# A graph attention step on VectorE: one product over four heads, the carry in two operations, and TensorE as collector of the gathers' landings

## What was changed

VectorE's work in an attention step goes from 25 instructions to 16. The four products (one per head) become one instruction over all four heads. The carry of the last step's sums into this step, four fused multiply-adds of 65 elements behind the products, becomes one multiplication of 260 elements into a small tile ahead of the product, and one addition of 260 elements into PSUM behind it. VectorE no longer waits for the six gather semaphores itself: TensorE waits for them and raises one semaphore `s_landed` with a nop, for which VectorE waits. The four scans of 845 elements stay, and stay where they were between the small operations. In the feed-forward stage five semaphores for the loads of `own` become two that count.

```diff
...
+        carry = lastd[:, :, :].rearrange("p j q -> p (j q)")[:, 0:SUMS].rearrange("p (h f) -> p h f", h=H)
...
             def logit_sum(k):
                 u = k % R
-                gathered(dve, k)
+                dve.wait_ge(s_landed, k + 1)
...
                 ch.wait(done["fw"])
-
-                wait_count(dve, s_rows, k - R + 1)
...
+            def carried(k):
+                dve.wait_ge(s_w, k + 1)
+                wait_count(dve, s_sums, scanned(k))
+                if k:
+                    v.tensor_tensor(carry, RS[:, (k - 1) % 2, :, :, T - 1],
+                                    decay[:, k % R, :].unsqueeze(2).to_broadcast([P, H, HR]), ALU.mult)
+
             def messages(k):
-                u = k % R
-                dve.wait_ge(s_w, k + 1)
-                for h in range(H):
-
-                    wait_count(dve, s_sums, H * (k - 1) + h + 1)
-                    w = by_head(ps_w)[:, h, 1:L].unsqueeze(2).to_broadcast([P, T, HR])
-                    last = v.tensor_tensor(ps_m[:, h, :, :].rearrange("p f t -> p t f"), G[:, u, :, h * HR:(h + 1) * HR], w, ALU.mult)
-                ch.add(last)
+                w = by_head(ps_w)[:, :, 1:L].rearrange("p h t -> p t h").unsqueeze(3).to_broadcast([P, T, H, HR])
+                ch.add(v.tensor_tensor(ps_m.rearrange("p h f t -> p t h f"), G[:, k % R, :, 0:SUMS].rearrange("p t (h f) -> p t h f", h=H),
+                                       w, ALU.mult))
                 done["msg"] = ch.mark()
 
             def carry_in(k):
                 ch.wait(done["msg"])
-                dve.wait_ge(s_sums, H * k)
-                for h in range(H):
-                    first = ps_m[:, h, :, 0:1]
-                    last = v.scalar_tensor_tensor(out=first, in0=RS[:, (k - 1) % 2, h, :, T - 1:T], scalar=decay[:, k % R, h:h + 1],
-                                                  in1=first, op0=ALU.mult, op1=ALU.add)
-                ch.add(last)
-                done["msg"] = ch.mark()
...
+                if k:
+                    first = ps_m[:, :, :, 0]
+                    ch.add(v.tensor_tensor(first, first, carry, ALU.add))
+                    done["msg"] = ch.mark()
...
             for k in range(STEPS):
+                sums = 0 < k <= LATE
                 logit_sum(k)
-                sums = 0 < k <= LATE
-                if sums and k > 1:
+                if sums:
                     carry_in(k - 1)
-                for h, stage in enumerate((logit_leaky, max_forward, max_backward, below_max)):
-                    stage(k)
+                logit_leaky(k)
+                for i, stage in enumerate((max_forward, max_backward, below_max, None)):
                     if sums:
-                        sums_of(k - 1, h)
+                        sums_of(k - 1, i)
+                    if stage:
+                        stage(k)
+                carried(k)
                 messages(k)
...
+        def tensor_attend(pe):
+            for k in range(STEPS):
+                gathered(pe, k)
+                pe.nop(nofuse=True).then_inc(s_landed, 1)
...
-        s_own = [sem(f"s_own{b}") for b in range(NF)]
+        s_own = [sem(f"s_own{n}") for n in range(2)]
...
```

More of the change, by code:

```diff
@@ L510, in attention @@
         s_sums = sem("s_sums")
+        s_landed = sem("s_landed")
         s_datt = sem("s_datt")
@@ L529, in by_head, with scans, scanned @@
             return ap.rearrange("p (h l) -> p h l", l=L)
+        def scans(k):
+            return H
+        def scanned(k):
+            return sum(scans(n) for n in range(k))
         def gathered(eng, k):
@@ L969, in carry_in, with sums_of @@
                 ch.wait(done["msg"])
-                dve.wait_ge(s_sums, H * k)
-                for h in range(H):
-                    first = ps_m[:, h, :, 0:1]
-                    last = v.scalar_tensor_tensor(out=first, in0=RS[:, (k - 1) % 2, h, :, T - 1:T], scalar=decay[:, k % R, h:h + 1],
-                                                  in1=first, op0=ALU.mult, op1=ALU.add)
-                ch.add(last)
-                done["msg"] = ch.mark()
-            def sums_of(k, h):
-                if h == 0:
+                if k:
+                    first = ps_m[:, :, :, 0]
+                    ch.add(v.tensor_tensor(first, first, carry, ALU.add))
+                    done["msg"] = ch.mark()
+            def sums_of(k, i):
+                n = H // scans(k)
+                if i == 0:
                     ch.wait(done["msg"])
                     wait_count(dve, s_rows, k - 1)
-                v.tensor_tensor_scan(RS[:, k % 2, h, :, :].rearrange("p f t -> p (f t)"), keep[:, k % 2, :, :].rearrange("p f t -> p (f t)"),
-                                     ps_m[:, h, :, :].rearrange("p f t -> p (f t)"), 0.0, ALU.mult, ALU.add).then_inc(s_sums, 1)
+                v.tensor_tensor_scan(RS[:, k % 2, i * n:(i + 1) * n, :, :].rearrange("p h f t -> p (h f t)"),
+                                     keep[:, k % 2, :, :].rearrange("p f t -> p (f t)"),
+                                     ps_m[:, i * n:(i + 1) * n, :, :].rearrange("p h f t -> p (h f t)"),
+                                     0.0, ALU.mult, ALU.add).then_inc(s_sums, 1)
             for k in range(STEPS):
+                sums = 0 < k <= LATE
                 logit_sum(k)
-                sums = 0 < k <= LATE
-                if sums and k > 1:
+                if sums:
                     carry_in(k - 1)
-                for h, stage in enumerate((logit_leaky, max_forward, max_backward, below_max)):
-                    stage(k)
+                logit_leaky(k)
+                for i, stage in enumerate((max_forward, max_backward, below_max, None)):
                     if sums:
-                        sums_of(k - 1, h)
+                        sums_of(k - 1, i)
+                    if stage:
+                        stage(k)
+                carried(k)
                 messages(k)
@@ L998, in vector_attend @@
                     carry_in(k)
-                    for h in range(H):
-                        sums_of(k, h)
+                    for i in range(scans(k)):
+                        sums_of(k, i)
         def tensor_prepare(pe):
@@ L1134, in tensor @@
             tensor_prepare(pe)
+            tensor_attend(pe)
             tensor_fix(pe)
@@ L1220, in own_rows @@
                 t0, t1 = FT[b:b + 2]
-                sp.dma_start(own[:, b % 2, 0:t1 - t0, :], haug.rearrange("(p i) c -> p i c", i=NT)[:, t0:t1, :]).then_inc(s_own[b], 16)
+                sp.dma_start(own[:, b % 2, 0:t1 - t0, :], haug.rearrange("(p i) c -> p i c", i=NT)[:, t0:t1, :]).then_inc(s_own[b % 2], 16)
             def send(q):
@@ L1290, in own_tile @@
                 if i == 0:
-                    pool.wait_ge(s_own[b], 16)
+                    pool.wait_ge(s_own[b % 2], 16 * (b // 2 + 1))
                     pool.wait_ge(s_part, b + 1)
@@ L1350, in own_tile @@
                 if i == 0:
-                    act.wait_ge(s_own[b], 16)
+                    act.wait_ge(s_own[b % 2], 16 * (b // 2 + 1))
                     act.wait_ge(s_part, b + 1)
@@ L1532, in all_weighted @@
                 ch.add(gathered(b, 0, n))
-                dve.wait_ge(s_own[b], 16)
+                dve.wait_ge(s_own[b % 2], 16 * (b // 2 + 1))
                 own_rows(b, OWN_ACT[b], n).then_inc(s_scaled, 1)
```

## The computation

```python
def _gat_forward(x, edge_index, W, att_src, att_dst, bias):     # N = 6250 nodes, 206,250 edges sorted by dst, 4 heads of 64
    h = (x @ W).reshape(n, HEADS, HID)
    a_src = jnp.einsum('nhf,hf->nh', h, att_src)
    a_dst = jnp.einsum('nhf,hf->nh', h, att_dst)
    e = jax.nn.leaky_relu(a_src[src] + a_dst[dst], NEG_SLOPE)
    m = jax.ops.segment_max(e, dst, num_segments=n)
    num = jnp.exp(e - m[dst])
    denom = jax.ops.segment_sum(num, dst, num_segments=n)
    alpha = num / denom[dst]
    msg = alpha[:, :, None] * h[src]
    out = jax.ops.segment_sum(msg, dst, num_segments=n)
    return jax.nn.relu(out.reshape(n, HEADS * HID) + bias)

def step(h, _):                                                 # 30 times, on 6250 rows of 256
    h = h + 0.01 * jnp.tanh(h)
    h = h * jax.nn.sigmoid(h)
    h = _layernorm(h, ln_w, ln_b)
    return (jnp.einsum('bsc,dc->bsd', h, W) + b, None)

x = x + _L0_gnn_ref(_layernorm(x), edge_index, ...)
x = x + _L0_ffn_ref(_layernorm(x)[None], ...)[0]
```

## Baseline

| | |
|---|---|
| time, median of 3 runs | 3748.71 us (3747.95 to 3753.78) |
| profiled execution | 3756.26 us, span 3754.4 us |
| VectorE busy | 3044.2 us (81%), 7257 instructions |
| GpSimd busy | 2998.6 us (80%), 2871 instructions |
| ScalarE busy | 2423.7 us (65%) |
| TensorE busy | 1542.9 us (41%) |

### Profiler output for the unedited kernel

How to read it: one execution, slowest core, us unless ns; L and a number is a source line. 1 busy time by engine, 2 the same in 40 slices (tenths; PEclk the granted TensorE clock), 3 DMA queues, 4 the chain that set the end, 5 groups by cost and what they waited for, 6 DMA issues and landing times.

```text
span 3754.4 us, 38964 instructions
## 1 busy us (share of the span) xinstructions
PE 1542.9 (41%) x7562; PEld 1325.8 (35%) x7562; DVE 3044.2 (81%) x7257; ACT 2423.7 (65%) x3681; POOL 2998.6 (80%) x2871
## 2 busy tenths in 40 slices
PE   2400000000000000000000028999999999999998
PEld 1300000000000000000000027888888888888887
DVE  7477877777777877787778868888888898888898
ACT  4344444444444444444444547899999999999997
POOL 7777777777777777777777748998989898888887
PEclk8755555555555555555555559999999999999999
DMA  7366666666666666666666640477777777777777
GB/s 204 130 202 213 211 221 221 214 209 220 221 216 211 217 221 220 207 216 221 219 209 217 235 148 15 123 177 187 181 186 185 172 183 174 170 173 173 177 186 188
DMA packets 649205, 720.45 MB, mean 192 GB/s; under 512 B 513249, under 2 KB 515458, under 8 KB 632948
## 3 DMA queue, kind: packets, MB, share of 16 engines
q1 hardware_dynamic: 563604, 486.62, 44.1%
q0 software_dynamic: 83824, 230.16, 21.1%
q10 hardware_dynamic: 1536, 1.18, 0.1%
HBM read 249.79 MB, written 352.38 MB: 160 GB/s over the span
## 4 chain that ended last, share of the span: by engine, by line
POOL 39%; PE 20%; issue 17%; DMA 13%; ACT 4%; SPq 3%; DVE 2%; ACTq 0%; DVEq 0%; POOLq 0%
POOL G L747 36%; PE ps L1676 16%; DMA turned<-hs 6%; DMA G<-haug,idx 3%; SPq L1231 3%; DMA h2T<-turned 3%; PE ps L1662 2%; POOL h L1301 1%; ACT hs L1398 1%; ACT th L1409 1%; PE psum L1026 1%; ACT h L1386 1%; DVE Hs L1586 0%; POOL S L1278 0%; POOL adz L727 0%
## 5 line engine op out<-in xcount | busy, mean ns | idle before, releaser
L747 POOL DMA_INDIRECT G<-haug,idx x1612 | 1524.8, 946 | 495.7 <-issue 485.9
L1676 PE MATMUL ps<-WT,h2T 128*128 128x256 f32 x5880 | 1341.4, 382 | 30.4 <-DMA h2T<-turned 29.2
L1676 PEld LDWEIGHTS ps<-WT,h2T 128*128 128x128 f32 x5880 | 1093.4, 191 | 187.3 <-DMA h2T<-turned 53.4
L1301 POOL TENSOR_TENSOR h<-Hs,th 128x512 f32<-128x512 f32 (+1 forms) x750 | 937.0, 1261 | 139.6 <-ACT th L1409 133.8
L983 DVE TENSOR_TENSOR_SCAN RS<-keep,psum 128x845 f32<-128x845 f32 x496 | 940.2, 1898 | 0.2
L1068 PE MATMUL psum<-AD,ones 128*128 128x512 f32 x2 | 2.1, 1138 | 2051.1 <-DVE AD L1085 2051.1
L1586 DVE SCALAR_TENSOR_TENSOR Hs<-ps,rs,b 128x256 f32<-128x256 f32 x1470 | 676.9, 461 | 157.3 <-PE ps L1676 145.0
L654 ACT ACTIVATE G<-RS 128x845 f32<-128x845 f32 x496 | 782.2, 1724 | 26.6 <-DVE RS L983 25.5
L1068 PEld LDWEIGHTS psum<-AD,ones 128*128 128x128 f32 x2 | 0.5, 313 | 2051.4 <-DVE AD L1085 2051.4
L646 ACT ACTIVATE decay<-el,ZC 128x4 f32<-128x4 f32 x124 | 37.0, 299 | 1043.8 <-DVE el L953 1043.8
L1568 DVE BATCH_NORM_STATS2 cst<-h 128x6 f32<-128x256 f32 x1470 | 547.3, 413 | 37.2 <-ACT h L1386 36.1
(11 more groups left out here) (164 smaller groups left out, 1182.6 us busy)
## 6 DMA issues: line engine op xcount, KB each, us to landing
sums<-G SPq DMA_DIRECT2D x124, 1716.0 KB, 6.5
turned<-hs SPq DMA_DIRECT2D x444, 256.0 KB
G<-haug,idx POOLq DMA_INDIRECT x1612, 2.9
h2T<-turned SPq DMA_TRANSPOSE x444, 3.6
haug<-G SPq DMA_DIRECT2D x7, 924.0 KB, 3.7
X<-x SPq DMA_DIRECT2D x7, 784.0 KB, 23.9
out<-X SPq DMA_DIRECT2D x24, 224.0 KB
own<-haug SPq DMA_DIRECT2D x5, 924.0 KB, 4.8
```

What stands on the lines that cost most here:

```text
L747: pool.indirect_dma_start(out=G[:, u, t, :], out_offset=None, in_=haug[:, :], in_offset=bass.IndirectOffsetOnAxis(ap=idx[:, i % 2, u * T + ...
L1301: g.tensor_tensor(h1[:, q.t, 0:n], chunk_rows(Hs, q.j, q.w), th[:, q.t, 0:n], ALU.add).then_inc(s_add, 1)
L1676: last = nc.tensor.matmul(ps_g[q.u][:, a * C:(a + 1) * C], h2T[:, q.u, (a * 2 + k) * P:(a * 2 + k + 1) * P], WT[:, k, :], start=(k == 0), ...
```

## Measured

Change in run time: +0.19%.

The changed kernel took 3759.34 us (median of 22 runs, 3755.22 to 3763.95), the kernel before 3751.99 us beside it (22 runs, 3746.05 to 3757.08). The ratio is 1.0019 with a 95% interval of 1.0012 to 1.0025: slower by about 7 us. The prediction had put it at 3748.2 us, 0.5 us under the kernel before, with a range up to 3753. Its starting point was the median of the first three runs of the kernel before, 3748.71 us, and the median of all 22 lies 3.3 us higher; of the 11.1 us by which the forecast missed, these 3.3 are no effect of the change. The profiled execution took 3762.86 us, its span was 3759.8 us.

What follows compares the result with a forecast made beforehand. GpSimd's back-to-back gather issues were taken to bound the attention stage (16.25 us a step, 124 steps about 2015 us). Only the last step's saving of 0.5 us counted: 3748.7 - 0.5 = 3748.2 us, range 3743.5 to 3753 us.

Steps and rivals of the forecast that it cites:

- the issue takes as long while VectorE idles as while it works: Attention stage: a GpSimd gather issue takes 0.95 us both under VectorE's products and scans and in its idle stretch.
- lands in an idle stretch that grows: Attention step: about 0.6 us of VectorE's 13 saved, only lengthening its idle wait from 3.2 to about 3.8 us.
- the stores and the gathers: Attention stage: claimed unchanged, like scans and ScalarE's copies, so no buffer comes free late; no time change.
- The sizes of the two carry operations: VectorE's attention step: two operations of 260 elements at 0.33 us each, 0.66 in place of 1.01 us.
- half rate of the single product: Way to a slower kernel: VectorE's step grows 3.6 to 3.9 us, total about 3800 us; slower by over 0.2%: 0.05.
- TensorE's hop: Start of the logit sum: TensorE's signalling adds 0.1 to 0.2 us, inside the slack except in the last step.
- the last step alone: End of the attention stage: only there is VectorE's work on the path, leaving about -0.5 us.

## Looking back

### Why the prediction was wrong

**Main cause, shown.** The forecast was 0.5 us less, and the kernel took 7.4 us more (3759.34 against 3751.99 us). The change made the carry of the earlier sums a VectorE instruction of its own, a product of 260 elements from two SBUF tiles, 0.61 us long. A gather issue of GpSimd that begins while it runs is held until about 0.17 us before its end. In the changed kernel's trace 52 of 1612 issues took 1.01 to 1.33 us instead of 0.95 and added 9.6 us, every one of them begun under that product. Gather issues follow each other with a gap of 0.30 us and set the length of the attention stage, which grew by 10.5 us. With one of the two operands moved to PSUM and nothing else changed, the product was still 0.61 us, 61 issues began under it over 0.19 us before its end, and none took over 1.0 us; the kernel was then 3.7 us over the kernel before, and the changed kernel, on another chip, 9.8. With the four fused carries put back the kernel was level (3743.13 against 3742.41 us).

How much an issue is held can be read from two rows of the changed kernel's timeline: a carry product ran from 1026.61 to 1027.21 us, an issue under it began at 1026.80, and 0.41 - 0.17 = 0.24 us is what its 1.19 us are above 0.95. The same difference fits the others within 0.03 us: a product that ended 0.23 us after the issue's start held it 0.05, one that ended 0.36 after held it 0.18, one that ended 0.55 after held it 0.37.

The Trainium skill, "SBUF — State Buffer", in the section "SBUF: two separate sides", says in substance that a VectorE instruction with two SBUF inputs takes a read interface which it shares with GpSimd, and that whichever starts first has it for the whole instruction. The held issues and the run with one operand in PSUM agree with that. Two points go beyond it. An issue that began up to 0.17 us before the product's recorded end was not held measurably, so the recorded end is not the end of the hold. And the same page, in the section "Who interferes with whom", infers that such a product, unlike a copy in a two-port mode, does not stall the making of DMA descriptors. Here it delayed the issue of indirect gathers, 9.6 us in all; such an issue also has its row numbers in SBUF, and no run here tells whether the reading of these or the making of descriptors was held.

**The step that failed: "the issue takes as long while VectorE idles as while it works".** The rows were right and were taken too widely. The products and scans they showed read one operand from PSUM, and the additions and small scans with two SBUF tiles of the kernel before last 0.25 us or less in the median (0.32 at most), so by the 0.17 us above they could as a rule hold an issue by 0.08 us at most; no issue took over 1.005 us. The fused carries read one tile and a factor per partition from SBUF, and 74 issues that began over 0.19 us before their end took no longer than 0.96 us. The new carry product was of a kind and length that no row of the kernel before showed.

**The step that the saved time "lands in an idle stretch that grows", with "the stores and the gathers" unchanged: wrong too, supported by one pair of runs.** Behind the logit sum the four fused carries (1.01 us) gave way to one addition (0.43 us), so the scans, ScalarE's copies and the store of the sums came about 0.6 us earlier in the step. Before, the store was issued 0.7 us or more after the start of the next step's last gather issue in 110 of 113 steps. In the changed kernel it came at 0.62 us or less in 27 of them, and in just these that gather landed about 7 us after its issue began instead of 3, as a rule just after the store's own landing: 27 late landings in place of 3. VectorE's slack absorbs the lateness itself, but it has two prices. Gathers wait longer for earlier landings (1.2 us in the changed kernel's trace, about 3 with the decay factors in PSUM): with no held issues at all the kernel was still 3.7 us over the kernel before (interval of the ratio 1.0003 to 1.0021), and one more VectorE operation of 0.41 us ahead of the scans, which moves the store later again, brought it level (3742.51 against 3742.23 us). And a late step, and the one that follows it without an idle stretch, shift the carry product against the gather issues: 47 of the 52 held issues lie in such steps, which are 60 of the 124. In the undisturbed steps the product as a rule ended too early to hold the next issue (in 57 of 63). So how many issues were held, and with it the size of the loss, hung on how the product fell against the gather issues, which nothing in the change was meant to set.

**The sizes of the two carry operations: too small.** They were put at 0.33 us each, from their 260 elements. They took 0.61 and 0.43, so 1.04 us in place of 1.01: nothing was saved there. The product of four heads took 3.67 us against an estimate of 3.6 and 3.85 before. The feared half rate of the single product did not come about.

**TensorE's hop: smaller than feared, and no cause.** It was put at 0.1 to 0.2 us. In the last step the logit sum came 0.28 us after the landing, 0.29 us before the change. With VectorE waiting for the gathers itself the kernel took 1.0024 times the kernel before (3752.62 us), and the changed kernel on its chip as much (3752.03 us).

**Right:** VectorE does not set the length of the attention stage; the last step alone became shorter, by 0.3 us (forecast 0.5), and that is lost in a spread of 9 to 11 us.

**Open:** the feed-forward stage. In the profiled executions the attention stage grew by 10.5 us and the median time by 7.4; for the changed kernel on a second chip the two were 12.2 (against the first chip's stage before) and 9.8 us. What follows the last logit sum took 1573.7 us before and 1567.8 after, but among the six other traces, whose work there is the same, it varied by 6 us as well (1555.5 to 1561.2). No run here was made to divide that spread. Nor is it known whether the addition behind the product has a part in the late landings beyond moving the store.

### What to carry to other kernels

Where GpSimd's issues are back to back and set the pace, a VectorE instruction is not free because VectorE has slack: look at where its operands lie, and where one would read two SBUF tiles for over about 0.2 us, put an operand in PSUM, or fuse it as the four carries were. Fewer instructions is no measure of that; look at the longest of the pacing instructions, not at their median. And an operation moved or shortened off the critical path still moves the store behind it: compare the store's start with that of the transfer whose rows it might go ahead of.

### What the runs showed of the hardware

- A VectorE product from two SBUF tiles (0.61 us) held GpSimd's indirect gather issue until 0.17 us before the product's recorded end; the same product with one PSUM operand, of the same 0.61 us, never did (61 occasions). Of the issues that began within 0.05 us of the start of such a product, seven were not held and one was.
- Between two such products back to back (0.61 and 0.58 us) a held issue gets through: it was held for 0.17 us, not until the second ended.
- Fused multiply-adds that read one tile and a per-partition factor from SBUF (0.32 us each) held no issue that began over 0.19 us before their end (74 occasions in the kernel before, 67 with the four of them put back).
- 260 elements took 0.61 us as a product whose SBUF operand is read at a stride of 13 elements and whose other one is broadcast, from SBUF or PSUM alike, and 0.43 us as an addition into PSUM.
- A store of 1716 KB issued up to 0.62 us after the start of a gather's issue (the issue takes 0.95 us) went with a landing of that gather at about 7 us, just after the store's own; issued 0.63 us after it or later, with one at about 3 us.
